# Attention of the last block after an LSTM: the last part in turns of two half tiles, scores of four heads side by side

**Trace summary.** One profiled execution on the slowest core, in us unless ns is written; L12 is line 12 of the kernel. 1 busy time (PEld: TensorE's weight loads), 2 busy tenths in 40 slices (PEclk: granted clock), 3 DMA queues, 4 the chain that ended last, 5 costly groups with the idle time before them and its releaser, 6 DMA issues.

```text
span 2400.7 us, 138967 instructions
## 1 busy us (share of the span) xinstructions
PE 2091.7 (87%) x59472; PEld 1641.0 (68%) x59472; DVE 1663.7 (69%) x14520; ACT 1020.1 (42%) x4931; POOL 2.0 (0%) x5
## 2 busy tenths in 40 slices
PE   6888888888888889888998888888888888898888
PEld 4555677767777777767777666666666766776666
DVE  5777566667777777777777777777777777776343
ACT  2333234444444444444444444444444444444223
POOL 0000000000000000000000000000000000000000
PEclk9999899999999999999999999999999999999899
DMA  4011000000000000000000000000000000000000
GB/s 167 30 48 39 29 4 13 4 13 6 6 13 4 13 8 13 4 13 8 4 13 4 13 8 13 4 13 4 8 13 4 13 8 4 4 4 8 1 1 6
DMA packets 10105, 35.03 MB, mean 15 GB/s; under 512 B 1414, under 2 KB 4358, under 8 KB 9099
## 3 DMA queue, kind: packets, MB, share of 16 engines
q1 hardware_dynamic: 9484, 26.13, 3.0%
HBM read 16.16 MB, written 9.96 MB: 11 GB/s over the span
## 4 chain that ended last, share of the span: by engine, by line
PE 61%; DVE 29%; ACT 6%; issue 4%; DMA 0%; SPq 0%; DVEq 0%
PE gates_ps L313 31%; DVE gates_t L919 11%; ACT tanh_oc L754 6%; DVE state L921 5%; DVE h_ring L927 5%; DVE products L909 4%; PE gates_o_ps L322 4%; PE misc_ps L515 3%; PE scores_ps L376 3%; PE scores_ps L363 3%; PE scores_ps L351 2%; PE misc_ps L516 2%; DVE mx L897 2%; PE misc_ps L531 1%; PE misc_ps L532 1%
## 5 line engine op out<-in xcount | busy, mean ns | idle before, releaser
L313 PE MATMUL gates_ps<-Wh,h_ring 128*2 128x96 f32 (+1 forms) x32768 | 878.8, 248 | 270.8 <-DVE h_ring L927 263.9
L313 PEld LDWEIGHTS gates_ps<-Wh,h_ring 128*2 128x2 f32 (+1 forms) x32768 | 647.7, 97 | 462.4 <-DVE h_ring L927 421.4
L746 ACT ACTIVATE state<-gates_t 128x6 f32<-128x6 f32 x2048 | 387.1, 213 | 1030.6 <-DVE gates_t L919 1030.1
L919 DVE STREAM_TRANSPOSE gates_t<-gates_ps 128x96 f32<-128x96 f32 x2048 | 459.2, 262 | 479.5 <-PE gates_ps L313 476.2
L754 ACT ACTIVATE tanh_oc<-state 128x4 f32<-128x4 f32 x2048 | 381.7, 205 | 161.6 <-DVE state L909 161.6
L909 DVE CUSTOM_DVE_ANT_1 products<-state 128x4 f32<-128x4 f32 x4096 | 423.9, 160 | 0.0
L322 PE MATMUL gates_o_ps<-Wh,h_ring 128*2 128x64 f32 (+3 forms) x16384 | 417.7, 220 | 0.0
L927 DVE SCALAR_TENSOR_TENSOR h_ring<-tanh_oc 128x2 f32<-128x2 f32 x2048 | 329.5, 161 | 113.4
L909 DVE DVE_READ_ACCUMULATOR2_ANT state<- 128x1 f32 x4096 | 339.4, 83 | 0.0
L322 PEld LDWEIGHTS gates_o_ps<-Wh,h_ring 128*2 128x2 f32 (+3 forms) x16384 | 320.8, 98 | 0.2
L921 DVE STREAM_TRANSPOSE state<-gates_o_ps 128x64 f32<-128x64 f32 x1024 | 252.9, 247 | 0.8
(11 more groups left out here) (134 smaller groups left out, 1533.8 us busy)
## 6 DMA issues: line engine op xcount, KB each, us to landing
gate_inputs<-PT SPq DMA_DIRECT2D x15, 512.0 KB, 3.5
xp_st<-gate_inputs SPq DMA_DIRECT2D x15, 512.0 KB, 3.9
out<-out_rows SPq DMA_DIRECT2D x16, 128.0 KB, 1.8
xT<-x_t SPq DMA_DIRECT2D x1, 1664.0 KB
kv_all<-wx SPq DMA_DIRECT2D x1, 1024.0 KB, 4.9
Wh<-wh SPq DMA_DIRECT2D x1, 1024.0 KB, 9.7
Wqk<-w_qk SPq DMA_DIRECT2D x1, 1024.0 KB
kv_all<-b_x SPq DMA_DIRECT2D x1, 512.0 KB, 7.0
```

The lines of the kernel that those rows point to most:

```text
L313: last = mm(gp[b][LANES * j:LANES * j + BATCH * (st + 1), 0:IFG], lhsT, rhs[:, at:at + IFG], start=start, stop=stop, skip_group_check=True ...
L746: nc.scalar.activation(gates[:, b, :, 0:O_AT].rearrange("p r g -> p g r"), Tsb[b][:, :].rearrange("p (g r) -> p g r", g=O_AT)[:, :, BATCH ...
L919: v.transpose(Tsb[b][:, :], gp[b][:, 0:IFG]).then_inc(ifg_done[b], 1)
```

**Timings so far.**

| | before |
|---|---|
| time, median of 3 | 2407.46 us |
| time of the profiled execution | 2402.43 us |
| its span | 2400.7 us |
| TensorE matmuls, busy | 2091.7 us (87%) |
| TensorE weight loads, busy | 1641.0 us (68%) |
| VectorE, busy | 1663.7 us (69%) |
| ScalarE, busy | 1020.1 us (42%) |
| chain that ended last | TensorE 61%, VectorE 29%, ScalarE 6%, issue 4% |
| transfers | 35.03 MB, 15 GB/s |

**Reference program.**

```python
def step(carry, xp_t):
    prev_h, prev_c = carry
    h_bar = xp_t + prev_h @ Wh
    i = sigmoid(h_bar[:, 0:H]); f = sigmoid(h_bar[:, H:2*H])
    o = sigmoid(h_bar[:, 2*H:3*H]); g = tanh(h_bar[:, 3*H:4*H])
    next_c = f * prev_c + i * g
    next_h = o * tanh(next_c)
    return (next_h, next_c), next_h
x = x + lstm(x, h0=cond)            # 1024 steps, one after the other
qkv = x @ c_attn_w + c_attn_b
k = concat([img @ uk_w.T + uk_b, k_word]); v = concat([img @ uv_w.T + uv_b, v_word])
scores = q @ k.T / sqrt(16)         # causal: key j is seen where j <= i + 1
attn = softmax(scores + mask)
x = x + (attn @ v) @ c_proj_w + c_proj_b
```

**Modification.**

`body(PHASES, 0, 0, 0, 1)` is gone; its work is in the turn i = -1 of the new `last_body`, between the projections and maxima of tile 0. A turn i makes the first half (4 key blocks) of the transposed scores of all four heads with `scores_t`, which uses 32 rows of the array per head, then the second half. `q_head`, which held the queries of each head with zeros around them, is replaced by `q_max`. The maximum is in the queries already, so that the image scores are one product and not two. The projections of the next tile stand first in the turn, in the banks `gp`. The denominators, their reciprocals (now 4 columns), and the output product of the tile before follow in the next turn, in the bank `gp_o`. `warm` issues products of the identity with a constant whose results nobody reads: 14 in the turn -1, 2 in each other. Each use has a semaphore of its own.

```diff
...
@@ -354,17 +347,6 @@
                     last = mm(bank[:, (nb - 1) * BLOCK:nb * BLOCK], identh[:, :], tri_h[:, :], start=False, stop=True,
                               skip_group_check=True)
                 return last
-
-            def scores_t_head(tile, c, j, total):
-
-
-                for kb in range(c, min(c + CHUNK, total)):
-                    o = S[j][:, (kb - c) * BLOCK:(kb - c + 1) * BLOCK]
-                    last = mm(o, kv_all[:, tile, kb * BLOCK:(kb + 1) * BLOCK], q_head[:, j, :], start=True,
-                              stop=kb != total - 1, skip_group_check=True)
-                    if kb == total - 1:
-                        last = mm(o, identh[:, :], tri_th[:, :], start=False, stop=True, skip_group_check=True)
-                last.then_inc(p2_ready[c // CHUNK], 1)
 
...
-            def image_scores_t(tile):
-
-                o = misc[0:QUADS, 0:BLOCK]
-                mm(o, KIMG[:, tile, :], qT[:, :], start=True, stop=False)
-                mm(o, MT[:, MAX_ROW::LANES], ident[:, :], start=False, stop=True).then_inc(misc_ready, 1)
...
-            def last_body(n, start, before):
-                T = BEFORE + n
-                late = T - BODIES * CHUNK
-                m = n + 1
+            def last_body(i, m, front):
+                back = i >= 0
+                tile, total = (i, PHASES) if back else (BODIES - 1, PHASES - 1)
...
+                def spread_reciprocals_of(count):
+                    pe.wait_ge(rec_made, count)
+                    for j in range(QUADS):
+                        last = mm(gp_o[quad(j), 0:BLOCK], rec_q[:, j:j + 1].to_broadcast([P, LANES]), ident[:, :],
+                                  start=True, stop=True, tile_position=(0, LANES * j))
+                    last.then_inc(spread, 1)
+
+                def output_product(of, count):
+                    pe.wait_ge(OT_made, count)
+                    mm(gp_o[:, 0:D], OT[:, :], Wp[:, of % TILES, :], start=True, stop=True).then_inc(out_proj, 1)
+
+                def warm(bank, count):
+
+                    for _ in range(count):
+                        mm(bank[:, 0:BLOCK], ident[:, :], tri[:, :], start=True, stop=True, skip_group_check=True)
+
+                def denominators_of(count):
+                    pe.wait_ge(pv_taken, count)
+                    mm(gp_o[:, 0:QUADS], oT[:, :], sel[:, ::LANES], start=True, stop=True).then_inc(den_cols, 1)
+
+                def image_scores_of_next():
+                    mm(misc[:, 0:QUADS], qT[:, :], KIMG[:, m, :], start=True, stop=True).then_inc(img_proj, 1)
+
...
+
+                def image_value():
+                    mm(gp_o[:, 0:BLOCK], VIMG[:, tile, :], PTi[:, :], start=True, stop=False, skip_group_check=True)
 
                 def maxima_to_rows():
...
-                def p2(c, j):
-                    if c == 0:
-                        pe.wait_ge(exp_done[1], QUADS * (late - 1) + j + 1)
-                        if j == 0:
-                            pe.wait_ge(misc_free, queries_in)
-                    else:
-                        pe.wait_ge(exp_done[0], QUADS * T + j + 1)
-                    scores_t_head(n, c * CHUNK, j, PHASES)
...
+                    pe.wait_ge(v_taken, m + 1)
+                    pe.wait_ge(mt_done, BEFORE + m + 1)
+                    nc.tensor.transpose(misc[:, 0:P], MT[:, :], ident[:, :]).then_inc(max_rows, 1)
+
+                if not back:
+
+                    pe.wait_ge(exp_done[0], QUADS * BEFORE)
+                    scores_t(tile, range(CHUNK + 2, total), total)
+                    for b in range(KT):
+                        pe.wait_ge(ifg_done[b], SEQ)
+                    pe.wait_ge(o_done, SEQ)
+                    pe.wait_ge(misc_free, misc_use(PHASES - 1, BODIES - 1, 1, 1, "img2") + 1)
+                    pe.wait_ge(x1_evac, 2 * BODIES * PHASES)
+                    project(1, gp[1], k_proj)
+                    project(0, gp[0], q_proj)
                     for b in range(BATCH):
                         for k in range(KT):
                             lo = b * D + k * P
                             last = nc.tensor.transpose(misc[:, lo:lo + P], X[:, k, b, :], ident[:, :])
-                    last.then_inc(misc_ready, 1)
-                    for_max(6, 7)
+                    last.then_inc(rows_proj, 1)
+                    warm(gp_o, 2)
+                    pe.wait_ge(qk_taken, 1)
+                    for_max(0, 1)
+                    warm(gp_o, 3)
+                    for_max(2)
+                    pe.wait_ge(rows_taken, 1)
+                    image_scores_of_next()
+                    warm(gp_o, 2)
+                    for_max(3)
+                    own_values()
+                    for_max(4)
+                    pe.wait_ge(exp_done[1], QUADS * LATE)
+                    image_value()
+                    values(tile, gp_o, range(CHUNK), total)
+                    for_max(5)
+                    values(tile, gp_o, range(CHUNK, total), total).then_inc(pv_sums, 1)
+                    for_max(6)
+                    warm(S[0], 3)
+                    for_max(7)
+                    warm(S[0], 4)
                     maxima_to_rows()
                     return
-                p2(0, 0)
-                open_misc("img2")
-                image_scores_t(n)
-                p2(0, 1)
-                if start:
-                    project("q", 0)
-                p2(0, 2)
-                if before:
-                    output_product("proj", n - 1, T)
-                if start:
-                    project("k", 1)
-                p2(0, 3)
-                if start:
-                    image_scores()
+
+                if front:
+                    project(1, gp[1], k_proj)
+                    project(0, gp[0], q_proj)
+                denominators_of(i + 1)
+                pe.wait_ge(q_made, i + 1)
+                pe.wait_ge(exp_done[1], QUADS * (LATE + i))
+                scores_t(tile, range(CHUNK), total)
+                spread_reciprocals_of(i + 1)
+                if front:
+                    pe.wait_ge(qk_taken, m + 1)
                     for_max(0, 1)
-                p2(1, 0)
-                if start:
-                    for_max(2)
+                output_product(i - 1, i + 1)
+                mm(misc[0:QUADS, 0:BLOCK], KIMG[:, tile, :], q_max[:, :], start=True, stop=True).then_inc(img_scores, 1)
+                if front:
+                    for_max(2, 3)
+                pe.wait_ge(out_added, i + 1)
+                warm(gp_o, 2)
+                pe.wait_ge(exp_done[0], QUADS * (BEFORE + i + 1))
+                scores_t(tile, range(CHUNK, total), total)
+                pe.wait_ge(img_exp, i + 1)
+                if front:
+                    image_scores_of_next()
+                    for_max(4)
                     own_values()
-                p2(1, 1)
-                if start:
-                    for_max(3, 4)
-                p2(1, 2)
-                if start:
                     for_max(5)
-                p2(1, 3)
-                if start:
-                    for_max(6)
-                pe.wait_ge(misc_free, last_use(n, "img2") + 1)
-                mm(gp_o[:, 0:BLOCK], VIMG[:, n, :], PTi[:, :], start=True, stop=False,
-                   skip_group_check=True)
-                values(n, gp_o, range(0, CHUNK), PHASES)
-                if start:
-                    for_max(7)
-                pe.wait_ge(exp_done[1], QUADS * (late + 1))
-                values(n, gp_o, range(CHUNK, PHASES), PHASES).then_inc(pv_ready, 1)
-                if start:
+                image_value()
+                values(tile, gp_o, range(CHUNK), total)
+                if front:
+                    for_max(6, 7)
+                pe.wait_ge(exp_done[1], QUADS * (LATE + i + 1))
+                values(tile, gp_o, range(CHUNK, total), total).then_inc(pv_sums, 1)
+                if front:
                     maxima_to_rows()
-                open_misc("sel")
-                pe.wait_ge(oT_ready, n + 1)
-                mm(misc[:, 0:BLOCK], sel[:, :], oT[:, :], start=True, stop=True).then_inc(misc_ready, 1)
-                if not start:
-                    output_product("end", n, T + 1)
+                else:
+                    denominators_of(i + 2)
+                    spread_reciprocals_of(i + 2)
...
+                    act.wait_ge(v_proj, m + 1)
+                    nc.scalar.activation(kv_all[:, m, SEQ + (PHASES - 1) * P:], misc[:, 0:P], ACT.Copy).then_inc(v_taken, 1)
+
+                if back:
+                    if front:
+                        take_k()
+                        take_q()
+                    for j in range(QUADS):
+                        exp(0, j)
+                    act.wait_ge(img_scores, i + 1)
+                    nc.scalar.activation(PTi[:, :], misc[0:QUADS, 0:BLOCK], ACT.Exp).then_inc(img_exp, 1)
+                    for j in range(QUADS - 1):
+                        exp(1, j)
+                    if front:
```

(203 more changed lines are left out.)

24 lines of the change are left out of this document (1 added, 23 removed).

**Outcome.** Faster: a run takes 2.6% less time than it did.

The kernel takes 2344.99 us (median of 4 runs, 2342.42 to 2350.03) where it took 2407.57 us: a ratio of 0.9741, interval 0.9718 to 0.9763. The profiled execution has a span of 2341.1 us instead of 2400.7.

The account below looks back on a forecast made before the run. TensorE was taken to set the pace after the recurrence, busy 18.0 of 20 us. Savings of 42 us over seven turns, about 4 in the last and 3 in the lead sum to 49 us: 2358 us, range 2342 to 2382.

Parts of the forecast that it names:

- the side-by-side products: Transposed scores of each turn after the recurrence: 64 passes take about 2.8 us instead of 9.5, so 6.7 us go.
- three query adds: In each turn, three of the four query adds, 0.28 us each, go too.
- a new wait of about 1.2 us: Between a turn's halves: four heads end together, ScalarE needs 2.4 us for their exponentials; 1.2 us of wait is left.
- a turn of 15.5 us: One tile's first query add to the next: about 15.5 us, 6 less than before, 42 us over seven turns.
- the two dummy products: In each turn, two added dummy products cost about 0.6 us, four passes of 149 ns each.
- the lead gives about 3 us: The lead after the recurrence, now laid over the last tile of the phase before, may give 3 us more.
- the last turn about 4: The last of the eight turns gains about 4 us, beside 42 us over the seven others.
- the risk is the clock: Last part: half clock throughout would double a turn's 13 us of TensorE work, ending near 2425 us; slower given 0.04.

**Why the prediction was right, and which of its terms were off.**

A turn runs from one tile's first query add to the next tile's, the lead from the end of the recurrence to the first such add. A pass is one of the two records of a float32 product. Dummies are products whose results nobody reads.

The main cause: in the last part TensorE got less work and lost its gaps at once, and the clock stayed full. Over seven turns the transposed scores fell from 68.0 to 16.4 us of TensorE, since the passes of four heads run side by side (37 ns a pass instead of 152); TensorE's idle time fell from 13.2 to 0.6 us; the granted clock was 1.00 (2.4 GHz) instead of 0.95. The turn went from 21.8 to 13.9 us. Neither part alone gives the whole:

| products | order, banks, dummies | turn | granted clock in it | time |
|---|---|---|---|---|
| one head at a time | old | 21.8 us | 0.95 | 2402.7 to 2407.6 us |
| four side by side | old | 24.3 us | 0.55 | 2414.5 us |
| four side by side | old, dummies in the waits | 18.0 us | 0.95 | 2374.6 us |
| one head at a time | new | 19.05 us | 1.00 | 2381.3 us |
| 32 rows, one head after the other | new | 31.1 us | 0.53 | 2476.6 us |
| four side by side | new | 13.9 us | 1.00 | 2345.0 us |

So in the new order the products are worth 5.1 us a turn (19.05 to 13.9), and order, banks and dummies 2.7 us with the old products (21.8 to 19.05). Of these, 0.7 us is the clock: a turn of the kernel before that ran at 1.00 took 21.08 us. Order and banks were not run apart. In the old order the products lose 2.5 us a turn. There the small products wait for one another through one bank, but TensorE's idle time grew only from 1.9 to 2.4 us a turn; the rest is the clock, which was at 1.2 GHz for most of the time. With dummies added to that kernel the mean clock was 0.95 again and the turn 18.0 us. What lowered the clock is not shown.

- Forecast: the side-by-side products take 6.7 us from a turn, nearly all on the path. The mechanism was right, the size too large. TensorE's busy time on them fell by 7.4 us a turn (51.6 / 7), but part of that is the half clock of stretches before: with the one-head products in the new order, at 1.00, a 128-row pass took 123 ns and not 152, and 64 x (123 - 37) ns is 5.5 us. What the turn gained is 5.1 us, and with it went three query adds, which the prediction counted at 0.8 us more. So 7.5 us was forecast for what gave 5.1. That it lies on the path holds in the new order; with the products alone put in, the turn became longer.
- Forecast: a new wait of about 1.2 us, because the four heads of a half end together. This term was mis-sized. It is not there. Between the two halves stand 3.3 us of TensorE work, under which the four exponentials (2.4 us) fit, and TensorE's idle time is 0.08 us a turn (0.56 / 7). The dummies do not hide it: without them 2.7 us of work stand there, and TensorE was busy 19.93 of 20 us.
- Forecast: a turn of 15.5 us. Its own terms add up to 15.9 (21.6 - 6.7 - 0.8 + 0.6 + 1.2). Measured are 13.9. What the sum left out is what order and banks give back: 2.7 us (the 0.7 of the clock among them) after dummies that cost 0.7, so about 3.4 us. That the products were put 2.4 us too high made up for most of it, and the wait that did not come is the rest of the miss. So the forecast turn is nearer than its terms are, and that is luck.
- Forecast: the two dummy products cost 0.6 us a turn. That was right. Without them the turn is 13.16 us, 0.7 less, at a clock of 1.00. The kernel without them in the turns took 2333.2 us, a ratio of 0.9702 to the kernel before against 0.9741 with them, so the change would have done better without them.
- Forecast: the lead gives about 3 us, the last turn about 4. They gave 5.6 and 4.8 in the profiled execution. Together with the seven turns (55.2 instead of 42) the last part lost 65.6 us instead of 49. The lead's share is not a fixed one: the same lead took 18.2 us, 1.8 less than before, in the profiles of two other kernels, where its clock fell to 0.50. The time, 2345.0 us, lies in the low end of the range of 2342 to 2382 us, 3 us from its edge.
- Forecast: the risk is the clock; if 32-row products and waits kept it at half all along, the kernel would end near 2425 us. The danger was real, its cause is open. The clock fell with the products alone in the old order (2414.5 us at 0.55), and with the same 32-row products issued head by head in the new order, where there were no waits (2476.6 us, at 0.50 to 0.59). It did not fall in the turns of the changed kernel, which have the same 32-row passes side by side, nor in most turns of the kernel before, which have waits (1.00 where TensorE was busy 18.0 of 20 us). So neither of the two named conditions is enough by itself, and the waits are not needed for it. The price is a rough one: 26 us a turn instead of 21.6, over seven turns and less the 7 us of the lead and the last turn, gives about 2431 us, and no run shows the changed kernel at half clock.

That 32-row passes gain only by running together is a rule of the Trainium skill, in "TensorE: Matmul & The Clock Gate", section "Why this matters for your kernels": one product over 32 rows takes as long as one over 128, and the gain is that products on different row groups overlap. The runs agree: issued head by head, eight 32-row passes took 2.00 us in the chain at half clock, and eight 128-row passes of the kernel before took 2.04 us at half clock, while 32 passes of four heads side by side took 2.02 us at half clock in the old order. The piece of the chain before:

```profile
2230.28 2.04 PE scores_ps L363 x8
```

**What to carry to other kernels.**

Price a cheaper product by a run in which everything else stands still: its busy time here promised 7.4 us a turn and the turn gained 5.1, because the old busy time held stretches at half clock. Replacing a large product by a smaller one also changes what stands between the small operations, and it can change the clock: look at both. Here the cheaper products alone made the kernel slower, at a granted clock of 0.55, and an order in which the next tile's projections, the last tile's output and the maxima fill the gaps turned them into time. Dummies are a test as much as a tool: where they shortened the kernel (about 40 us in the old order), the clock was what it paid for, and where TensorE had no gaps they were a cost (0.7 us a turn).

**What the runs showed of the hardware.**

- The granted clock was 0.50 in a 20 us stretch in which TensorE showed matmuls for 20.00 us, all its score products being 32-row passes of one head after the other; it was 1.00 in a stretch with 19.85 us in which four heads ran side by side. Being busy in the profile did not say which clock was granted.
- The same code of the lead, with the same 14 dummies, ran at 1.00 in two profiles (14.3 us from the end of the recurrence to the first query add) and fell to 0.50 in two others (18.2 us). What decides it is not shown by these runs.
- A 32-row pass cost 37 ns beside its neighbours' passes at a granted clock of 1.00 and 69 ns at 0.55; behind passes on the same rows it cost 198 ns at 0.53. A 128-row pass cost 123 ns at 1.00.
